# Router products of a mixture-of-experts layer: expert weights as the stationary side, in four 32-column tiles, with the result turned back

### What does this kernel compute?

```python
# block 3; here S = 16 (the batch axis is attended), B = 256, 16 heads over 4 key heads
hidden_after_attn = hidden_states + proj_out
ln2_out = _layernorm(hidden_after_attn, ln2_weight, ln2_bias)
x = ln2_out.reshape(-1, H)
logits = jnp.einsum('th,eh->te', x, router_weight)        # 4096 x 8, from 256 features
gate = jax.nn.softmax(logits, axis=-1)
top_probs, top_idx = jax.lax.top_k(gate, 2)
h_mid = jax.nn.gelu(jnp.einsum('th,ehf->etf', x, moe_w1)) # 8 experts, 512 wide
expert_out = jnp.einsum('etf,efh->eth', h_mid, moe_w2)
# each token adds its two experts' rows, weighted by top_probs
```

### What was edited?

The router's two operands change places. Before, the 128 x 128 block of rows was loaded as weights and the 8 columns of w_router moved; for each of the 4 tiles one result of 128 tokens by 8. Now w_router, padded with zeros from 8 to 32 columns, is loaded and the 128 tokens move, and tile u of the group writes the 32 partitions from 32u: one result of 128 x 128 holds the logits of all 4 tiles, turned. ScalarE copies it from PSUM to SBUF (router_out, behind the queries of its turn), TensorE transposes it into another part of the same bank (turn_logits, behind the turning of the rows x), and VectorE reads 8 of each 32 columns from there. The counts of places move to columns 256 on of that bank.

```diff
+QUARTER = P // 4
+    logits_t = m.sb("logits_t", [P, P])
...
         def h_turned(g):
-            wait(act, s["logits_mm"], g)
+            wait(act, s["router_mm"], g)
...
+        def router_out(g):
+            act.wait_ge(s["router_mm"], g + 1)
+            wait(act, s["logits_mm"], g)
+            nc.scalar.activation(logits_t[:, :], p_r[:, 0:P], ACT.Copy).then_inc(s["logits_t"], 1)
...
                 queries(n + 1, 0)
                 queries(n + 1, 1)
+            if there(n - 2):
+                router_out(n - 2)
             if there(n):
                 prob_turned(n, 0)
...
         h_turned(GROUPS - 2)
+        router_out(GROUPS - 2)
         gates(GROUPS - 2)
...
         h_turned(GROUPS - 1)
+        router_out(GROUPS - 1)
         for e in range(1, 4):
             weights.make_high("w2", e)
...
             steps.need_apart(steps.mark(nc.vector.tensor_copy(logits[:, :, :],
-                                                              p_r[:, 0:NI * E].rearrange("p (u e) -> p u e", e=E))))
+                                                              p_r[:, P:2 * P].rearrange("p (u e) -> p u e", u=NI)[:, :, 0:E])))
...
-            places = p_r[:, NI * E:(2 * NI + 1) * E].rearrange("p (u e) -> p u e", e=E)
+            places = p_r[:, 2 * P:2 * P + (NI + 1) * E].rearrange("p (u e) -> p u e", e=E)
...
             wait(pe, s["slots_ready"], g)
-            for u in range(NI):
-                for c in range(C):
-                    ins = nc.tensor.matmul(p_r[:, u * E:(u + 1) * E], xh2_t[:, c, u, :], w_router[:, c, :],
+            wait(pe, s["logits_t"], g)
+            for c in range(C):
+                for u in range(NI):
+                    ins = nc.tensor.matmul(p_r[u * QUARTER:(u + 1) * QUARTER, 0:P], w_router[:, c, :], xh2_t[:, c, u, :],
                                            start=(c == 0), stop=(c == C - 1))
-            ins.then_inc(s["logits_mm"], 1)
+            ins.then_inc(s["router_mm"], 1)
+
+        def turn_logits(g):
+            pe.wait_ge(s["logits_t"], g + 1)
+            nc.tensor.transpose(p_r[:, P:2 * P], logits_t[:, :], ident[:, :]).then_inc(s["logits_mm"], 1)
...
                 turn_rows(n + 2, "x", s["xh1_ready"], xh1)
+            if there(n - 2):
+                turn_logits(n - 2)
             if there(n):
                 outputs(n)
...
         route(GROUPS - 2)
+        turn_logits(GROUPS - 2)
         count_places(GROUPS - 2)
         turn_rows(GROUPS - 1, "h", s["xh2_ready"], xh2[(GROUPS - 1) % SENDS])
         route(GROUPS - 1)
+        turn_logits(GROUPS - 1)
         count_places(GROUPS - 1)
...
-        "w_router": features_first(L0_ffn_router_weight),
+        "w_router": features_first(np.concatenate([L0_ffn_router_weight, np.zeros((QUARTER - E, D), np.float32)])),
```

More of the change, by code:

```diff
@@ L1007, in batch_axis_attention @@
     names = ("pool_const h_var h_rstd xh1_ready k_ready v_turned shift_done exp_done prob_ready "
-             "h_ready keep_done xh2_ready logits_mm shifted_ready gates_exp picked_ready place_mm slots_ready "
+             "h_ready keep_done xh2_ready router_mm logits_t logits_mm shifted_ready gates_exp picked_ready place_mm slots_ready "
              "pool_step dve_step").split()
@@ L1457, in route @@
             wait(pe, s["slots_ready"], g)
-            for u in range(NI):
-                for c in range(C):
-                    ins = nc.tensor.matmul(p_r[:, u * E:(u + 1) * E], xh2_t[:, c, u, :], w_router[:, c, :],
+            wait(pe, s["logits_t"], g)
+            for c in range(C):
+                for u in range(NI):
+                    ins = nc.tensor.matmul(p_r[u * QUARTER:(u + 1) * QUARTER, 0:P], w_router[:, c, :], xh2_t[:, c, u, :],
                                            start=(c == 0), stop=(c == C - 1))
-            ins.then_inc(s["logits_mm"], 1)
+            ins.then_inc(s["router_mm"], 1)
+        def turn_logits(g):
+            pe.wait_ge(s["logits_t"], g + 1)
+            nc.tensor.transpose(p_r[:, P:2 * P], logits_t[:, :], ident[:, :]).then_inc(s["logits_mm"], 1)
         def count_places(g):
             pe.wait_ge(s["picked_ready"], g + 1)
-            places = p_r[:, NI * E:(2 * NI + 1) * E]
+            places = p_r[:, 2 * P:2 * P + (NI + 1) * E]
             nc.tensor.matmul(places, prefix[:, :], picked[:, :, :].rearrange("p u e -> p (u e)"), start=True, stop=False)
@@ L1980, in decoder_kernel @@
                 "w_qkv2": m.sb("w_qkv2", [P, C, (REP + 2) * KV * HD]),
-                "w_proj": m.sb("w_proj", [P, REP, D]), "w_router": m.sb("w_router", [P, C, E]), "weights_in": m.sem("weights_in")}
+                "w_proj": m.sb("w_proj", [P, REP, D]), "w_router": m.sb("w_router", [P, C, QUARTER]), "weights_in": m.sem("weights_in")}
         keep |= {name: m.sb(name, [P, C]) for name in ("ln1_w", "ln1_b", "ln2_w", "ln2_b")}
```

### Where does the old version spend its time?

The page is one execution under the profiler, slowest core; times in us unless marked ns, Lnnn a source line. Parts: engine busy times, 40 slices in busy tenths (PEclk is TensorE's granted clock), DMA queues, the critical chain, the costliest instruction groups (busy, mean ns, idle before and its releaser), DMA issues.

```text
span 783.6 us, 19123 instructions
## 1 busy us (share of the span) xinstructions
PE 624.4 (80%) x5128; PEld 532.9 (68%) x5137; DVE 539.5 (69%) x1852; ACT 391.4 (50%) x923; POOL 315.6 (40%) x439
## 2 busy tenths in 40 slices
PE   4889999999961989999965139999999999997000
PEld 2669899889840667777755128888888888886000
DVE  1347877887855456888885746777777777775772
ACT  1245656565635556666534425555555555553133
POOL 0035776767642002566677722222222222222321
PEclk9999999999985899999986569999999999999555
DMA  6062444344311000111112322222222222221874
GB/s 197 8 184 80 124 138 125 99 136 123 96 28 27 1 3 3 43 57 57 56 57 75 125 63 75 68 81 68 81 68 81 68 78 70 70 79 47 272 247 124
DMA packets 47580, 68.12 MB, mean 87 GB/s; under 512 B 10576, under 2 KB 34256, under 8 KB 47536
## 3 DMA queue, kind: packets, MB, share of 16 engines
q1 hardware_dynamic: 39120, 45.23, 20.0%
q0 software_dynamic: 6480, 17.87, 6.1%
q10 hardware_dynamic: 1936, 4.46, 1.9%
HBM read 40.21 MB, written 23.12 MB: 81 GB/s over the span
## 4 chain that ended last, share of the span: by engine, by line
PE 41%; DVE 11%; DMA 6%; issue 4%; ACT 3%; POOL 3%; SPq 2%; DVEq 0%; ACTq 0%; POOLq 0%
PE half_bank L145 9%; PE half_bank L147 8%; PE half_bank L146 8%; PE half_bank L1854 5%; DMA out_dram<-all_w 4%; PE half_bank L1373 2%; PE half_bank L1835 2%; PE half_bank L1449 2%; POOL dispatched L949 2%; ACT all_w L1615 1%; PE half_bank L1361 1%; DVE region_k_diag L1216 1%; PE half_bank L1460 1%; DVE region_v_turned L1229 1%; ACT region_w_hi L896 1%
## 5 line engine op out<-in xcount | busy, mean ns | idle before, releaser
L1674 POOL DMA_INDIRECT results<-all_w_qkv,ex_home x71 | 68.2, 961 | 201.1 <-DVE all_w_qkv L1798 182.0
L1706 ACT ACTIVATE region_hid_hi<-half_bank 128x256 fp32r<-128x256 f32 x142 | 46.8, 381 | 80.6 <-PE half_bank L1854 80.6
L145 PE MATMUL half_bank<-region_w_hi,region_hid_hi 128*128 x284 | 81.1, 286 | 2.5 <-DVE region_hid_lo L1790 2.5
L949 POOL DMA_INDIRECT dispatched<-all_xh,all_slot_u x64 | 68.6, 1071 | 31.2 <-issue 16.6
L146 PE MATMUL half_bank<-all_w,region_hid_hi 128*128 x284 | 79.6, 280 | 0.0
L147 PE MATMUL half_bank<-region_w_hi,region_hid_lo 128*128 x284 | 79.5, 280 | 0.0
L1798 DVE TENSOR_SCALAR all_w_qkv<-half_bank,ex_gate 128x256 f32<-128x256 f32 x71 | 34.3, 484 | 48.7 <-PE half_bank L147 48.7
L1693 ACT ACTIVATE all_xh<-half_bank,all_ln_b,all_ln_w 128x128 f32<-128x128 f32 x142 | 57.8, 467 | 18.9 <-PE half_bank L1835 18.9
L145 PE MATMUL half_bank<-region_w_hi,region_x_hi 128*128 x142 | 62.5, 440 | 0.5 <-DVE region_x_lo L1783 0.5
L145 PEld LDWEIGHTS half_bank<-region_w_hi,region_hid_hi 128*128 128x128 f32 x284 | 53.2, 187 | 12.9 <-issue 9.9
L1700 ACT ACTIVATE all_w_proj<-half_bank 128x512 f32<-128x512 f32 x71 | 42.5, 599 | 38.9 <-PE half_bank L147 38.9
(11 more groups left out here) (240 smaller groups left out, 1797.0 us busy)
## 6 DMA issues: line engine op xcount, KB each, us to landing
all_xh<-dispatched SPq DMA_DIRECT2D x71, 130.5 KB, 2.1
all_w<-in_moe_w_dram SPq DMA_DIRECT2D x32, 256.0 KB, 3.1
all_w<-results SPq DMA_DIRECT2D x12, 512.0 KB, 6.6
all_resid<-at_x SPq DMA_DIRECT2D x32, 128.5 KB
shared_x_t<-in_x_t_dram SPq DMA_DIRECT2D x16, 256.0 KB, 4.2
at_x_tok<-in_x_dram SPq DMA_DIRECT2D x16, 256.0 KB, 4.2
out_dram<-all_w ACTq DMA_DIRECT2D x6, 512.0 KB
all_w<-results SPq DMA_DIRECT2D x8, 256.0 KB, 3.3
```

Of the source, the lines that this page charges most:

```text
L145: nc.tensor.matmul(out, a_hi, b_hi, start=(start and i == 0), stop=False)
L949: nc.gpsimd.indirect_dma_start(out=dram["dispatched"], out_offset=bass.IndirectOffsetOnAxis(ap=keep["slot_u"][g % SENDS][:, u, k:k + 1], a ...
L1674: nc.gpsimd.indirect_dma_start(out=dram["results"], out_offset=bass.IndirectOffsetOnAxis(ap=home[par][:, 0:1], axis=0), in_=ym[par], in_of ...
L1706: nc.scalar.activation(hid_hi[par][:, cs, :], p_t[half], ACT.Copy).then_inc(s["hid_high"], 1)
```

### How fast was the old version?

| | before |
|---|---|
| median of three runs | 786.55 us |
| the profiled execution, its own time | 785.53 us |
| its span in the profile | 783.6 us |
| TensorE matmuls busy | 624.4 us (80%) |
| TensorE weight loads busy | 532.9 us (68%) |
| VectorE busy | 539.5 us (69%) |
| ScalarE busy | 391.4 us (50%) |
| GpSimd busy | 315.6 us (40%) |
| 340 to 356 us of the span: TensorE, VectorE, ScalarE, GpSimd busy | 15.13, 14.22, 9.59, 9.51 us of 16 |
| 424 to 440 us: the same | 6.13, 9.05, 12.07, 12.47 us of 16, granted clock 0.51 |

### Faster or slower?

New time over old: 1.0044, so close to no change.

28 runs of the changed kernel took 787.10 to 795.77 us, median 790.88; 28 of the kernel before 782.11 to 791.81, median 787.33. The ratio is 1.0044, with a 95% interval from 1.0024 to 1.0063: 3.5 us slower. Forecast were 1.3 us less.

The account below looks back on a forecast made before the run. The turns were taken as bound by a cycle between VectorE and TensorE without the router. 0.5 us from six turns and 0.5 to 1 us at the experts' first load summed to 1.3 off 786.55: 785.3 us, 8 in 10 between 781 and 788.5.

Parts of the forecast that it names:

- the router is off the path in the turns: Loop turns: router not on the VectorE-TensorE cycle; 1.2 us saved per turn become waits, 0.5 us gained over six turns.
- The price of the new router: Router's 1.95 us per turn to 0.5 to 0.8; behind last turn 1.1 us, plus 0.9 for copy, transpose, hand-overs.
- What arrives at the experts: Behind the last turn: last slots 1.5 us earlier, of which 0.5 to 1 us reaches the experts' first load.
- the last stall: Behind the last turn the router is exposed, 3.55 us at the halved clock; last slots to come 1.5 us earlier.
- the way to a slower kernel that I named: In every turn: extra ScalarE trip delays probability copies and outputs, 0.4 us a turn, last stall longer; about 789 us.

### Why was the prediction wrong?

**The main cause.** The kernel became slower in a part that the change doesn't touch. The new router adds 23 instructions to TensorE's program (8 transposes, each a load and a product, and 7 waits) ahead of the loop that works through the expert tiles, and so moves that loop. At its new place TensorE pauses 0.14 us more in every pass of two tiles, behind the loop's branch: 7.32 us and not 7.18, and 32 x (7.321 - 7.184) = 4.4 us over the loop. With the old router and 23 waits that do nothing in the same place, the kernel took 793.1 us against 787.5 (medians of 7 and 30 runs), a ratio of 1.0069 (1.0040 to 1.0097), with the same pauses; with 64 such waits added to the new router, which move the loop on to another place, it took 785.4 us, 0.9979 of the kernel before (0.9956 to 1.0003), and the passes 7.18 us.

**That the router is off the path in the turns: right.** I said that the time saved there would turn into waits for VectorE, and put 0.5 us on all turns. TensorE's waits for VectorE before the second half of the probabilities and before the outputs grew from 0.21 to 1.05 and from 0.46 to 1.01 us, and from the first group's slots to the fifth's the traces show 78.69 us before and 78.29 after, 0.4 us. The other kernels repeat this: 78.6 to 78.7 us with the old router, 78.3 with the new one.

**The price of the new router: right.** In a turn its products took 0.65 us for 0.5 to 0.8 expected, and behind the last turn, at the halved clock, 1.08 us for 1.1. Copy, transpose and hand-overs took 0.90 us (1.98 - 1.08) there, for 0.9.

**What arrives at the experts: right.** I expected the last slots 1.5 us earlier behind the turns and 0.5 to 1 us of that at the experts' first load. From the fifth group's slots to the last's it became 39.12 to 37.78 us, 1.3 us less, and 0.6 us of it were given back before the first expert tile, where the sending of rows by GpSimd is the limit. Together 117.81 + 19.48 against 116.07 + 20.08 us: 1.1 us came through, for 1.3 forecast.

**The step that failed: the sum ended there.** The forecast added up what the turns and the last stall give back and left out the 262 us of the expert stage, at no change and without a reason given. No line of that stage was changed, but it was 4.4 us longer, and 4.4 - 1.1 = 3.3 us is about the 3.5 us between the medians. The range from 781 to 788.5 us, which the measured 790.88 lies above, held only what the router could do to its neighbours, and the way to a slower kernel that I named, ScalarE's extra copy holding up the probabilities, didn't happen: the turns did not grow, and in the turn read, behind its 0.3 us, ScalarE copied the first half of the probabilities and still waited 0.35 us for TensorE before the second.

**What the profile before could have told.** The waits of the weight loads in the expert loop were there before, 5.3 and 3.8 us in 200, put down to "issue", to no semaphore and no DMA. TensorE was busy for 199.95 of those 200 us, so anything added to such a wait would lengthen the stage. The Trainium skill, Runtime: NRT & Kernel Launch, Instruction fetch mechanics, has a program arrive in blocks of 16 KiB, 256 instructions. The trace agrees as far as it shows this: 24 packets and 0.39 MB on TensorE's instruction queue before, 25 and 0.41 MB after. By that section a taken branch stalls where its target has left the window. Here no block came in between 475.5 and 723.1 us, while the loop of the changed kernel ran, and the pause was paid all the same, in every pass.

**What stays open.** Shown is that the place of the loop alone makes the loss, and that the pause moves with it. Where it goes is shown as well: of the 0.14 us, 0.12 lie between the first of the twelve weight loads behind the branch and the register read of an expert number ahead of the transposes (1.10 us before, 1.21 after). Why TensorE's sequencer comes to that read later at some places is not shown. That it is a border between blocks of 256 instructions is argued from the pause that moved up with the loop and from the block size that the Trainium skill gives, not shown: moved by 87 instructions, to where no border should lie in it, the loop was no faster than in the kernel before, and moved by 12, with the border then expected two thirds down the products, it lost next to nothing. Why the loop moved by 12 instructions loses 0.01 us in a pass, by 23 and by 27 0.14 and 0.16, and by 87 nothing, isn't explained by any run. The last stretch, from the last product to the end, was 3.0 us longer in the one trace after than in the one before, and longer in each of the six traces with instructions added to TensorE's program (64.8 to 67.7 us) than in the two without (62.3 and 63.4). It wasn't pursued; the 3.5 us between the medians are accounted for without it, and the changed kernel moved by 64 more has the longer stretch (64.9 us) at a median of 785.4 us.

### What carries over to other kernels?

A change that adds instructions to an engine's program moves every loop behind them in it. Where such a loop fills the engine, compare its time per pass in both traces before anything is said of the change itself; if only that differs, a few waits that are long satisfied, put where the engine is idle anyway, tell the change from its place. Here they turned a loss of 0.44% into 0.9979 of the time before (0.9956 to 1.0003), which is no loss and not surely a gain.

And before a product is made cheaper, look at what the engine meets next: 1.3 us saved in each turn became 0.4 us over four of them, since TensorE mostly reached its next wait for VectorE sooner.

### What did the runs show of the hardware that was not expected?

The pause hangs on a few instructions, in a loop during which no block of instructions was fetched from its first branch on: moved by 0, 12, 23, 27 and 87 instructions, two tiles take 7.18, 7.19, 7.32, 7.34 and 7.17 us.

The time lies ahead of an instruction that the lists of waits don't name: in the tile behind the branch TensorE's register read of an expert number starts 1.09 to 1.11 us behind the first of the twelve weight loads where there is no loss, and 1.21 or 1.27 us behind it where there is; in all eight traces the transposes follow that read's start by 0.55 to 0.59 us.

Behind the branch, in each of the eight traces, TensorE has a first step of 0.145 us or more where 0.12 is usual, and 0.24 us or more ahead of the transposes, where the tile without a branch shows 0.12 to 0.13; that part, some 0.15 us in a pass, no place of the loop took away.
